# Softmax attention of a small transformer, rearranged as one stage of 37 cycles

### What does this kernel compute?

```python
q = (x @ Wq.T).reshape(B, S, H, hd).transpose(0, 2, 1, 3)
k = (x @ Wk.T).reshape(B, S, H, hd).transpose(0, 2, 1, 3)
v = (x @ Wv.T).reshape(B, S, H, hd).transpose(0, 2, 1, 3)
q = _rope(q)
k = _rope(k)
scores = jnp.einsum('bhqd,bhkd->bhqk', q, k) * scale
causal = jnp.tril(jnp.ones((S, S), dtype=bool))
scores = jnp.where(causal, scores, jnp.finfo(scores.dtype).min)
attn = jax.nn.softmax(scores, axis=-1)
out = jnp.einsum('bhqk,bhkd->bhqd', attn, v)
```

### What does the change do?

The nine stages become one stage, written out without a loop, of 37 cycles. In cycle c the scores of turn c-4 and the transposes and output of turn c-5 are made, and three of the twelve dense pieces (eight projections, four values) of chunk c // 4. TensorE's order in a cycle is scores, one dense piece, the transposes of the turn before, two dense pieces, the output of the turn before. The output moves to PSUM bank 5, which it shares with the second half of the transposes. Projections read x_hi and x_lo directly, and the padded copies (now two of each) serve the values alone.

```diff
-        b["SH"] = sb(ctx, "chunk_hi", [P, HALVES, CB, PAD], F32R)
-        b["SL"] = sb(ctx, "chunk_lo", [P, HALVES, CB, PAD], F32R)
+        b["SH"] = [sb(ctx, f"chunk_hi{i}", [P, HALVES, CB, PAD], F32R) for i in range(2)]
+        b["SL"] = [sb(ctx, f"chunk_lo{i}", [P, HALVES, CB, PAD], F32R) for i in range(2)]
...
-        def step(attended, projected, parity):
-
-            attention_step(nc, psum, bank, xh_c, xl_c, ident, identb, emask, b, attended, projected,
-                           (QT[parity], KX[parity], VB[parity]), (QT[1 - parity], KX[1 - parity], VB[1 - parity]))
-
-        step(None, 0, 1)
-        with nc.Fori(0, CHUNKS // 2 - 1) as i:
-            step(i * 2, i * 2 + 1, 0)
-            step(i * 2 + 1, i * 2 + 2, 1)
-        step(CHUNKS - 2, CHUNKS - 1, 0)
-        step(CHUNKS - 1, None, 1)
-
-
-def attention_step(nc, psum, bank, xh_c, xl_c, ident, identb, emask, b, c, nxt, now, then):
+        b.update(QT=QT, KX=KX, VB=VB)
+        attention_pipeline(nc, psum, bank, xh_c, xl_c, ident, identb, emask, b)
+
...
-    out_bank = bank[0][:, 0:4 * SEQ]
+    out_bank = bank[5][:, 0:4 * SEQ]
...
-            def project(n):
+            def project(k, n):
                 if n >= 2:
-                    pe.wait_ge(roped_c if n % 2 == 0 else roped_s, (n - 2) // 2 + 1)
+                    pe.wait_ge(roped_c if n % 2 == 0 else roped_s, IP * k + n // 2)
+                elif k >= 1:
+                    pe.wait_ge(v_out, 4 * (IP * k - 1 + n))
...
-                passes = [x for k in range(HALVES) for x in split_products(
-                    wh[:, tensor, k, m * P:(m + 1) * P], wl[:, tensor, k, m * P:(m + 1) * P],
-                    SH[:, k, :, 0:SEQ], SL[:, k, :, 0:SEQ])]
+                passes = [x for h in range(HALVES) for x in split_products(
+                    wh[:, tensor, h, m * P:(m + 1) * P], wl[:, tensor, h, m * P:(m + 1) * P],
+                    xh_c[:, h, k, :], xl_c[:, h, k, :])]
...
+            def values(k, p):
+                if p == 0:
+                    pe.wait_ge(in_hi, HALVES * (k + 1))
+                    pe.wait_ge(in_lo, HALVES * (k + 1))
...
-            def score(p):
-                if c is None:
-                    return
-                if p >= 1:
-                    pe.wait_ge(shifted, p)
-                if p >= 2:
-                    pe.wait_ge(out_lo, p - 1)
+            def score(n):
+                c, p = n // IP, n % IP
+                if p == 0:
+                    pe.wait_ge(roped, IP * (c + 1))
+                    pe.wait_ge(k_wide_0, 2 * (c + 1))
+                    pe.wait_ge(k_wide_1, 2 * (c + 1))
+                if n >= 1:
+                    pe.wait_ge(shifted, n)
...
-            def turn(p):
-                if c is None:
-                    return
-                pe.wait_ge(normed, p + 1)
+            def turn(n):
+                pe.wait_ge(normed, n + 1)
                 for i in range(PAIRS):
-                    if p >= 1 and i % 4 == 0:
-                        pe.wait_ge(p_out, 2 * (p - 1) + i // 4 + 1)
+                    if n >= 1 and i % 4 == 0:
+                        pe.wait_ge(p_out, 2 * (n - 1) + i // 4 + 1)
+                    if n >= 1 and i == 4:
+                        pe.wait_ge(out_lo, n)
                     mm = nc.tensor.transpose(
                         bank[4 + i // 4][:, (i % 4) * P:(i % 4 + 1) * P],
-                        PR[:, p % 2, 2 * i:2 * i + 2, :].rearrange("p h k -> p (h k)"), ident[:, :])
+                        PR[:, n % 2, 2 * i:2 * i + 2, :].rearrange("p h k -> p (h k)"), ident[:, :])
                     if i % 4 == 3:
                         mm.then_inc(p_turned, 1)
 
-            def attend(p):
-                if c is None:
-                    return
-                pe.wait_ge(shifted, min(p + 2, IP))
-                if p >= 1:
-                    pe.wait_ge(out_lo, p)
-                for q in range(2):
-                    pe.wait_ge(p_out, 2 * p + q + 1)
...
+            def attend(n):
+                c, p = n // IP, n % IP
+                if p == 0:
+                    pe.wait_ge(v_out, 4 * IP * (c + 1))
+                pe.wait_ge(p_out, 2 * (n + 1))
+                for s in range(2):
+                    for i in range(PAIRS):
...
-            score(0)
-            project(0)
-            project(1)
-            score(1)
-            project(2)
-            project(3)
-            turn(0)
-            project(4)
-            attend(0)
-            project(5)
-            score(2)
-            project(6)
-            turn(1)
-            project(7)
-            attend(1)
-            values(0)
-            score(3)
-            turn(2)
-            values(1)
-            attend(2)
-            values(2)
-            turn(3)
-            values(3)
-            attend(3)
+            def dense(k, d):
+                if k >= CHUNKS:
+                    return
+                if d < JOBS:
+                    project(k, d)
+                else:
+                    values(k, d - JOBS)
+
+            for cycle in range(TURNS + IP + 1):
+                k, i = cycle // IP, cycle % IP
+                n = cycle - IP
+                if 0 <= n < TURNS:
+                    score(n)
+                dense(k, 3 * i)
+                if 0 <= n - 1 < TURNS:
+                    turn(n - 1)
+                dense(k, 3 * i + 1)
+                dense(k, 3 * i + 2)
+                if 0 <= n - 1 < TURNS:
+                    attend(n - 1)
...
+                k, i = cycle // IP, cycle % IP
+                n = cycle - IP
+                rope((cycle - 1) // IP, 3 * ((cycle - 1) % IP) + 2)
+                if 0 <= n < TURNS:
+                    shift(n)
+                rope(k, 3 * i)
+                if k < CHUNKS and i == 3:
+                    keys_in_pair(k)
+                if 0 <= n < TURNS:
+                    add_up(n)
+                rope(k, 3 * i + 1)
+                if k < CHUNKS and i == 0:
+                    low_in(k)
+                if 0 <= n - 1 < TURNS:
+                    low_out(n - 1)
...
+                k, i = cycle // IP, cycle % IP
+                n = cycle - IP
+                values_out((cycle - 1) // IP, 3 * ((cycle - 1) % IP) + 2)
+                if 0 <= n - 1 < TURNS:
+                    copy_turned(n - 1)
+                if 0 <= n < TURNS:
+                    exponentials(n)
+                if k < CHUNKS and i == 0:
+                    high_in(k)
+                if k < CHUNKS and i == 2:
+                    keys_in_pair(k)
+                values_out(k, 3 * i)
+                if 0 <= n - 1 < TURNS:
+                    high_out(n - 1)
+                values_out(k, 3 * i + 1)
...
+            for cycle in range(TURNS + IP):
+                k, i = cycle // IP, cycle % IP
+                if i in (1, 2):
+                    add_rotated(k, i)
+                normalise(cycle - IP)
+                if i in (0, 2):
+                    add_rotated(k, 3 * i // 2)
```

More of the change, by code:

```diff
@@ L503, in zero @@
             def zero(done):
-                for t in (b["SH"][:].bitcast(F32), b["SL"][:].bitcast(F32), QT[0][:], QT[1][:], VB[0][:], VB[1][:],
+                for t in (*(t[:].bitcast(F32) for t in b["SH"] + b["SL"]), QT[0][:], QT[1][:], VB[0][:], VB[1][:],
                           b["PR"][:]):
@@ L517, in softmax_attention, with attention_pipeline @@
                             + [(w[:, 5], woh[:], wol[:])])
[L519 to L532 removed]
+        b.update(QT=QT, KX=KX, VB=VB)
+        attention_pipeline(nc, psum, bank, xh_c, xl_c, ident, identb, emask, b)
+def attention_pipeline(nc, psum, bank, xh_c, xl_c, ident, identb, emask, b):
     Q, QS, K, KS, V = range(5)
@@ L539, in attention_step @@
     SH, SL, RC, RS, KT = b["SH"], b["SL"], b["RC"], b["RS"], b["KT"]
+    QT, KX, VB = b["QT"], b["KX"], b["VB"]
     PR, PT, MX, SM, RI = b["PR"], b["PT"], b["MX"], b["SM"], b["RI"]
-    QT, KX, VB = now
-    QTn, KXn, VBn = then
     jobs = ((Q, 0), (QS, 0), (K, 0), (KS, 0), (Q, 1), (QS, 1), (K, 1), (KS, 1))
+    JOBS = len(jobs)
+    TURNS = CHUNKS * IP
     def half(s):
         return slice(s * PAD, (s + 1) * PAD)
-    out_bank = bank[0][:, 0:4 * SEQ]
+    out_bank = bank[5][:, 0:4 * SEQ]
     scored = psum[:, 0:PPH, 0:4 * SEQ].rearrange("p g (h k) -> p g h k", k=SEQ)
-    with stage(nc, "in_hi", "in_lo", "proj", "roped_c", "roped_s", "roped", "k_wide",
+    with stage(nc, "in_hi", "in_lo", "proj", "roped_c", "roped_s", "roped", "k_wide_0", "k_wide_1",
                "v_proj", "v_out", "scores", "maxed", "shifted", "exped", "summed", "inverted",
                "normed", "p_turned", "p_out", "out_t", "out_hi", "out_lo") as (
-            block, in_hi, in_lo, proj, roped_c, roped_s, roped, k_wide,
+            block, in_hi, in_lo, proj, roped_c, roped_s, roped, k_wide_0, k_wide_1,
             v_proj, v_out, scores, maxed, shifted, exped, summed, inverted,
@@ L575, in project @@
                 mm.then_inc(proj, 1)
-            def values(p):
-                if nxt is None:
```

(156 more changed lines are left out.)

68 lines of the change are left out of this document (8 added, 60 removed).

### What did one profiled run look like?

One profiled execution on the slowest core, in us unless ns is written; L12 is line 12 of the kernel. 1 busy time (PEld: TensorE's weight loads), 2 busy tenths in 40 slices (PEclk: granted clock), 3 DMA queues, 4 the chain that ended last, 5 costly groups with the idle time before them and its releaser, 6 DMA issues. The chain is left out here.

```text
span 1974.5 us, 51686 instructions
## 1 busy us (share of the span) xinstructions
PE 1704.3 (86%) x22625; PEld 1511.2 (77%) x22625; DVE 1117.6 (57%) x2383; ACT 656.6 (33%) x1347; POOL 314.7 (16%) x284
## 2 busy tenths in 40 slices
PE   4677786789999999999999999966888888866689
PEld 4566675579988898999999999945777777756468
DVE  3655555574645546545546546466556566544885
ACT  3334444433322223222323222144333333322142
POOL 0232222520000000000000000044222232200630
PEclk9878988899999999999999999967667676555579
DMA  3100000110100000010101000010000000001001
GB/s 130 67 2 1 0 0 1 48 41 1 43 1 22 22 22 22 2 42 1 43 1 43 1 1 1 1 35 2 3 4 4 3 4 4 4 4 48 1 12 41
DMA packets 10253, 36.00 MB, mean 18 GB/s; under 512 B 3240, under 2 KB 6336, under 8 KB 7488
## 3 DMA queue, kind: packets, MB, share of 16 engines
q1 hardware_dynamic: 10048, 32.96, 4.8%
HBM read 30.47 MB, written 2.49 MB: 17 GB/s over the span
## 5 line engine op out<-in xcount | busy, mean ns | idle before, releaser
L1043 ACT ACTIVATE hidden<-bank,moe_b 128x512 f32<-128x512 f32 (+1 forms) x320 | 213.3, 668 | 537.1 <-PE bank L935 522.7
L952 PE MATMUL bank<-moe_w2h,hidden_hi 128*128 128x256 f32 x1216 | 345.7, 284 | 0.0
L952 PE MATMUL bank<-moe_w2l,hidden_hi 128*128 128x256 f32 x1216 | 344.0, 283 | 0.0
L952 PE MATMUL bank<-moe_w2h,hidden_lo 128*128 128x256 f32 x1216 | 344.0, 283 | 0.0
L935 PE MATMUL bank<-x_hi,moe_w1h 128*128 128x512 f32 (+1 forms) x640 | 243.7, 381 | 2.9 <-ACT hidden L1043 2.8
L935 PE MATMUL bank<-x_lo,moe_w1h 128*128 128x512 f32 (+1 forms) x640 | 242.4, 379 | 0.0
L935 PE MATMUL bank<-x_hi,moe_w1l 128*128 128x512 f32 (+1 forms) x640 | 242.1, 378 | 0.0
L1077 DVE SCALAR_TENSOR_TENSOR residual<-bank,gates,residual 128x256 f32<-128x256 f32 x152 | 73.5, 484 | 290.4 <-PE bank L952 290.4
L952 PEld LDWEIGHTS bank<-moe_w2h,hidden_hi 128*128 128x128 f32 x1216 | 233.1, 192 | 5.9 <-DVE residual L1077 4.3
L952 PEld LDWEIGHTS bank<-moe_w2l,hidden_hi 128*128 128x128 f32 x1216 | 233.2, 192 | 1.2
L952 PEld LDWEIGHTS bank<-moe_w2h,hidden_lo 128*128 128x128 f32 x1216 | 233.2, 192 | 0.0
(11 more groups left out here) (288 smaller groups left out, 3329.3 us busy)
## 6 DMA issues: line engine op xcount, KB each, us to landing
moe_w<-in_moe_w SPq DMA_DIRECT2D x16, 1024.0 KB, 4.7
patches<-in_patches SPq DMA_DIRECT2D x8, 864.0 KB, 4.5
out<-residual SPq DMA_DIRECT2D x19, 128.0 KB, 1.7
ffn_w<-in_ffn_w SPq DMA_DIRECT2D x2, 1024.0 KB, 6.0
att_w<-in_att_w SPq DMA_DIRECT2D x1, 1536.0 KB, 6.0
delta_w<-in_delta_w SPq DMA_DIRECT2D x1, 1280.0 KB
tok_w<-in_tok_w SPq DMA_DIRECT2D x1, 768.0 KB, 4.1
delta_wvf<-in_delta_wvf SPq DMA_DIRECT2D x1, 272.0 KB
```

The lines of the kernel that those rows point to most:

```text
L952: mm = nc.tensor.matmul(bank[4 + n % 3][:, 0:D], left, right, start=(i == 0), stop=(i == len(passes) - 1))
L1043: nc.scalar.activation(H[:, i % 4, 0:n], bank[i % 4][:, 0:n], ACT.Relu, bias=b1[:, x, f:f + 1]).then_inc(acted, 1)
```

### What were the times without the change?

| | |
|---|---|
| time, median of 3 runs | 1970.19 us (1968.81 to 1970.61) |
| the profiled execution's own time | 1976.24 us |
| its span in the trace | 1974.5 us |
| busy in the span: TensorE, VectorE, ScalarE, GpSimd | 86%, 57%, 33%, 16% |
| mean granted TensorE clock | 0.863 of full speed |
| attention, from the first chunk's copies to the last x_lo | about 106 to 363 us of the span |

### What did the forecast say?

TensorE's work or its wait for a turn's softmax was taken as the bound. Start 17.5, seven chunks 171.5 and tail 22 made 211 instead of 257 us; with hand-overs 44 us less, 1926 us, range 1912 to 1944 (8 in 10).

### What happened to the run time?

Change in run time: -2.5%.

| | before | after |
|---|---|---|
| time, median | 1970.4 us | 1921.16 us (1920.6 to 1923.32, 4 runs) |
| ratio after / before | | 0.9753 (95% interval 0.9737 to 0.977) |
| span of the profiled execution | 1974.5 us | 1918.8 us |
| busy: TensorE, VectorE, ScalarE, GpSimd | 86%, 57%, 33%, 16% | 87%, 58%, 34%, 17% |
| attention, from 106 us to the end of the last x_lo | 256.8 us | 206.9 us |

The change saves 49.2 us, and attention is 49.9 us shorter in the two traces. The spans differ by 55.7 us, because the profiled execution of before was itself some 6 us above its median.

A forecast was written before the change was run, and what follows sets the result against it.

The forecast's parts named there:

- TensorE's idle time falls at the barriers, before the outputs and before the late scores; memory plays no part.: Attention's middle steps: about 7 us of 29.9 us idle on TensorE, falling at these three places; nothing near a memory limit.
- The work of a step stays: 20.8 us at full clock.: TensorE's work for four cycles of attention: 22.8 us at clock 0.91 is 20.8 us at full clock, 5.2 us each.
- Seven chunks of 24.5 us, 171.5 us together, where they took 214.: Middle of attention: four cycles a chunk at 24.5 us, seven chunks 171.5 us instead of about 214 us.
- Both the loop of TensorE's work and the loop through the softmax need just over 5 us; on average 5.8 a cycle.: Per cycle: TensorE's work 5.2 us, copies through exponential, normalisation and transposes 5.1 us without hand-overs; about 5.8 us expected on average.
- 3 to 4 us a chunk for the cycles with values, as ScalarE copies them and only two PSUM banks lie between.: Cycles with values: ScalarE needs 5.4 us with three value copies, two PSUM banks separating them from TensorE; 3 to 4 us added.
- The start stays at 17.5 us.: Projecting start of attention: stays at about 17.5 us, against 18.0 us before.
- The tail goes from 25 to about 22 us.: End of attention without dense work: a chain of latencies, going from 25.0 to about 22 us.
- Each turn gets the same three dense pieces to cover its latencies: Every turn of attention: the same three dense pieces cover its latencies; no separate size given.
- A late normalisation could keep the clock at 0.6 in every cycle, 2001 us.: Rival: late normalisation blocks TensorE's order, 35 us a chunk instead of 30.6, 31 us more; chance of slower overall 0.03.

### Why was the prediction right?

The main cause of the outcome is that TensorE spends less time on the same 3008 matmuls of attention: its idle time fell from 61.4 to 36.4 us, at each chunk's end and before the scores above all, and its busy time from 196.0 to 170.5 us, at a mean clock of 0.92 instead of 0.86. Of the busy time, 13.6 us are projections that each take less at the higher clock, and 8.7 us are the outputs, whose matmuls take as long one by one but overlap more. No run varied the clock alone.

Three parts of the change bring this about. The first is that the stages run as one, without barriers and loop: 17 us alone. The second is that the output no longer shares the scores' PSUM bank; with it came another order of the output's matmuls: 16 us alone, of which the order may be the larger share, as the outputs took 17.7 us in this order with the shared bank too. These two parts together, put into the kernel before in its old order of pieces, made it 36.5 us faster, to 1934.7 us. The third is the new order, with the next chunk's scores and projections beside the last turn's softmax; it brings the last 13 us or so, to 1921.2 us. With only this overlap taken out, the new kernel took 1942.6 us, 21.4 us more. The new order needs the bank: with the output put back on the scores' bank it took 1959.3 us, only 11 us less than the kernel before, and seventeen scores waited 1.5 us each for x_lo in 130 us of the trace.

Point by point, with what the prediction said in a few words:

- **"TensorE's idle time falls at the barriers, before the outputs and before the late scores; memory plays no part."** Right. Before, TensorE's matmuls waited 17.6 us at the barriers, 14.4 us before the outputs and 8.6 us before the scores for x_lo, between 124 and 338 us; after, only 2.7 us of the second are left between 120 and 300 us. TensorE's busy time of a middle chunk went from 22.8 to about 20.5 us with the same 376 matmuls, at a clock of 0.96 to 1.00 instead of 0.91, and the idle time beside it from 7 to about 3 us. The transfers of memory kept their engines 1% busy.
- **"The work of a step stays: 20.8 us at full clock."** A little too long: at a clock of 1.00 a chunk of 376 matmuls kept TensorE busy for 19.98 us. The outputs explain about 1 us of this (8.7 us over eight chunks); the prediction did not look at the order of their matmuls.
- **"Seven chunks of 24.5 us, 171.5 us together, where they took 214."** They took 165.7 us (22.15, 24.36, 23.74, 23.66, 24.41, 23.70, 23.66), on average 23.7. Near, and 6 us short of the forecast. In part this is luck, as the next two points show: the plain cycles were forecast too long and the extra of the others too short.
- **"Both the loop of TensorE's work and the loop through the softmax need just over 5 us; on average 5.8 a cycle."** The two figures did not fit each other: 5.8 us a cycle are 23.2 us a chunk, and the sum used 24.5. The undisturbed cycles take 4.61 to 4.66 us between row maxima, less than either loop as forecast. The loop through the softmax had counted the transposes whole, while ScalarE's first copy starts 0.64 us after the first of them (132.47 behind 131.83 in the trace). TensorE's loop had divided the work of a chunk by four, and the work is not spread so: of two such cycles one holds 95 matmuls and 4.66 us of busy time, all of its length, and the other 86 matmuls and 3.9 us. The average of 5.9 us is carried by the other two cycles.
- **"3 to 4 us a chunk for the cycles with values, as ScalarE copies them and only two PSUM banks lie between."** Too small, and half of its reason is wrong. The cycle with three value pieces takes 6.6 us, 2.0 above the undisturbed ones, and TensorE waits in it 1.65 us for ScalarE's copies. But the worst cycle is the next one, 7.8 us, 3.1 above them, and the prediction did not name its cause: VectorE's two copies of x_lo into the padded chunk_lo now stand beside GpSimd's instructions and take 2.09 us instead of 0.55, which delays x_lo, the next row maximum and the transposes. So the extra is 5.1 us a chunk on top of 4 x 4.64 = 18.6 us, where 3 to 4 us on top of 20.8 were forecast. With the two copies moved by two places in VectorE's order, ahead of the row sum, they took 0.54 us, the cycle 5.75 to 6.0 us, and the kernel 1909.1 us, 12 us less; what is left of that cycle's excess, 1.1 to 1.4 us, was not looked into.
- **"The start stays at 17.5 us."** Missed: the first row maximum comes 14.3 us after 106 us, 19.0 before; counted from the end of the last x_lo ahead of attention it is 14.5 and 18.8 us. Most of this is the barrier, which stood between the first projections and the first scores: the old order as one stage, whose projections still waited for the padded copies, has 15.4 us. Reading x_hi and x_lo directly goes with the last 0.9 us.
- **"The tail goes from 25 to about 22 us."** Missed, with the wrong sign: from the first row maximum of the last chunk to the end it took 26.9 us, 23.7 before. The clock is 0.60 there, where it was 0.64. The forecast took the tail for a chain of latencies that gets shorter, and the new order makes it longer: the transposes of a turn stand behind the scores of the next, and the last turn of the chunk before is still to be finished. With the old order in the same one stage and with the output on the same bank, the tail took 22.9 us at a clock of 0.61, 4 us less. The misses at both ends nearly cancel (4.7 us gained, 3.2 us lost).
- **"Each turn gets the same three dense pieces to cover its latencies"**, as a part of the gain. Not borne out as it was built. With the overlap taken away, the even spread took 1942.6 us, 8 us more than the old uneven order with the same two other parts (1934.7 us). Its middle cycles were shorter (4.6 and 4.6 us against 5.9 and 4.9) and its first one longer (6.1 against 3.6), with the slow copies in it; what the spread is worth with these copies elsewhere stays open.
- **"A late normalisation could keep the clock at 0.6 in every cycle, 2001 us."** It did not happen where dense work is at hand: the clock is 0.96 to 1.00 there, and TensorE's matmuls waited for the normalisation only twice between 120 and 300 us, 2.4 us in all. It is 0.60 only in the tail.

44 us were forecast and 49.2 measured. The mechanism was right in that the standstills at the barriers and before the scores go; it left out the outputs' matmuls and the slow copies. That the total came so near is in part luck: start and tail missed in opposite directions, and so did the plain cycles and the extra of the others.

### What carries over to other kernels?

In a pipeline whose steps end in a drain, look first at the longest interval between two starts of the same instruction: here 12.6 us across a chunk's end, against 4.4 to 7.6 inside. Taking away the barrier alone leaves most of that drain, since it lies in the order of the engine that feeds the chain; the next step's first pieces have to be placed ahead of the last step's final ones, and a shared buffer that forbids this has to be split (here a PSUM bank: with the output put back on it, 38 of the 49 us are lost). Where TensorE's clock falls when it stands still, count that too: with the barriers and the loop taken away, its idle time fell by 7 us, and its busy time for the same matmuls by 9. Compare the busy time of each group of matmuls too, and not only the mean of one: 1024 of them took 8.7 us less in another order, at 208 and 213 ns each. Then compare the mean duration of every small instruction before and after: one that grew without a change of its work may stand beside the wrong neighbour, and moving it by a place or two may be worth as much as a whole part of the change.

### What did the runs show of the hardware?

VectorE's copy of 128x304 elements from SBUF to SBUF depends on what GpSimd does at that time. By the row of all sixteen copies, the kernel after has a mean of 987 ns where the kernel before had 316 (310 to 322):

```profile
L659 DVE CAST chunk_lo<-x_lo 128x304 fp32r<-128x304 f32 x16 | 15.1, 987 | 0.0
```

```profile
L674 DVE CAST chunk_lo<-x_lo 128x304 fp32r (+1 forms) x16 | 4.4, 316 | 12.2 <-PEq L69 12.2
```

With the copies moved to where GpSimd stands still, the mean is 310 ns:

```profile
L659 DVE CAST chunk_lo<-x_lo 128x304 fp32r<-128x304 f32 x16 | 4.3, 310 | 0.0
```

The TENSOR_SCALAR of the same size (k_in_pair) went the other way: 796 ns on average before (285 to 1345), where half of them ran beside GpSimd's instructions, and 370 to 380 ns in every one after. VectorE's row maximum takes 0.79 us beside GpSimd's instructions as without them (17 of the 32 in the kernel after run beside one), and so does its row sum; of the instructions of attention only VectorE's copy and its tensor-scalar operation show the slowdown.

The slowdown is no fixed factor: the instruction ends when GpSimd's has ended. In the kernel after the first copy of a chunk ran from 147.58 to 148.80 us and GpSimd's normalisation from 147.41 to 148.62; the second copy ended at 149.67 and the addition behind the normalisation at 149.48. In all seven chunks the second copy ends 0.17 to 0.19 us after that addition, and in the kernel before the pair of k_in_pair operations ends 0.16 to 0.18 us after the normalisation beside it, in all seven. GpSimd loses little, but not nothing: its normalisation stayed at 1.21 us, the additions beside the second copy took 0.90 to 0.91 us instead of 0.84, and the one that began at 110.46 us, beside a copy of the usual length, took 1.00 us. The Trainium skill, Advanced Engine Details and Errata, section VectorE Performance Modes, says that VectorE's second SBUF port is shared with GpSimd, that instructions which use both ports block each other with GpSimd's, and lists copy, cast and tensor_scalar, but neither tensor_tensor nor tensor_reduce, as able to run that way. These rows agree with it as to which instructions suffer, and that one blocks the other: a copy of 0.31 us took up to 1.22 us, until GpSimd's instruction was over.
